# Value weights loaded in eight fp32 parts between the first input tiles, with four waits and orders moved

## The edit

The value weights come as eight fp32 parts of 512 KB by plain DMAs on the queue of SyncE, between tile loads 0 to 4, into a buffer of their own, and VectorE casts each part to bf16. The value products of the first three tiles are done part by part, each tile in PSUM of its own (one more pair of banks, `xw[1]`, is used). TensorE starts with 56 matmuls on the identity whose results are not used. ScalarE runs one `Ln` at its start. Tile turns move into the value products of the tile before. The first score product of a sequence moves into its last value tile; ScalarE's wait for stored keys moves behind the first copies of the attention stage; the first three ring loads wait for a late key; the casts of the down weights go four at a time instead of three; the casting loads of the query and key weights begin at tile 7 instead of 4.

```diff
-    wv_in = nc.dram_tensor("wvt", [128, 8, D], F32, kind="ExternalInput").ap()
+    wv_in = nc.dram_tensor("wvt", [8, 128, D], F32, kind="ExternalInput").ap()
...
+    pvx = [pvk1, pvk0, xw[1]]
...
     def sync_program(e):
-        for i in range(NXR):
+        for i, first, last in ((0, 0, 0), (1, 0, 1), (2, 1, 4), (3, 4, 7), (4, 7, 8)):
             sync_x(e, i)
+            for c in range(first, last):
+                e.dma_start(out=wvf[:, c * 1024:(c + 1) * 1024], in_=wv_in[c]).then_inc(wv1_ld[c], 16)
         e.dma_start(out=bvb[:], in_=bv_in).then_inc(bv_ld, 16)
+        for i in range(5, NXR):
+            sync_x(e, i)
...
                 if o == 7:
+                    e.wait_ge(k_sq, s * 64 + 57)
                     for i in range(3):
                         sync_ring(e, s * 64 + i)
...
+    def pe_first(e, n):
+        for _ in range(n):
+            e.matmul(out=pw[1][:, 0:128], lhsT=ident[:], rhs=ident[:], start=True, stop=True)
+
+    def pe_values_piece(e, i, c):
+        e.wait_ge(x_placed, i + 1)
+        e.wait_ge(wv_cast, c + 1)
+        for hf in range(2):
+            ins = e.matmul(out=pvx[i][:, hf * 512:(hf + 1) * 512],
+                           lhsT=xq[0][:, c * 512 + i * 128:c * 512 + (i + 1) * 128],
+                           rhs=wv1[:, c * 1024 + hf * 512:c * 1024 + (hf + 1) * 512],
+                           start=(c == 0), stop=(c == 7), skip_group_check=True)
+        if c == 7:
+            ins.then_inc(v_mm, 1)
...
         if s == 0:
-            for i in range(30):
-                if i < 28:
-                    pe_turn(e, i)
-                if i >= 2:
-                    pe_values(e, 0, (i - 2) // 4, (i - 2) % 4)
+            pe_first(e, 56)
+            pe_turn(e, 0)
+            pe_values_piece(e, 0, 0)
+            pe_turn(e, 1)
+            pe_values_piece(e, 0, 1)
+            pe_values_piece(e, 0, 2)
+            for c in range(3):
+                pe_values_piece(e, 1, c)
+            pe_values_piece(e, 0, 3)
+            pe_values_piece(e, 1, 3)
+            pe_turn(e, 2)
+            for c in range(4):
+                pe_values_piece(e, 2, c)
+            for c in range(4, 8):
+                for i in range(3):
+                    pe_values_piece(e, i, c)
+                if c == 5:
+                    pe_turn(e, 3)
+            for i in range(3, 28):
+                pe_values(e, 0, i // 4, i % 4, i + 1 if i < 27 else None, 8 if i < 8 else 4)
             pe_fold(e)
...
-        pe_values(e, s, 7, 3)
+        pe_values(e, s, 7, 3, at=12, unit=64 * s)
...
             if b == 0:
-                pe_s1(e, n0)
                 pe_s5(e, n0)
...
+                e.activation(out=first_ln[:], in_=epsv[:, 0:1], func=AF.Ln)
...
-            e.wait_ge(kb_set, s + 1)
-            e.wait_ge(mt_st, 16)
-            for i in range(2):
-                e.wait_ge(kc_st[i], 16 * 4 * (s + 1))
...
+            if i == 0 and b == 0:
+                e.wait_ge(kb_set, s + 1)
+                e.wait_ge(mt_st, 16)
+                for k in range(2):
+                    e.wait_ge(kc_st[k], 16 * 4 * (s + 1))
             act_e11(e, n)
...
+    def dve_cast(e, c):
+        e.wait_ge(wv1_ld[c], 16)
+        e.tensor_copy(out=wv1[:, c * 1024:(c + 1) * 1024], in_=wvf[:, c * 1024:(c + 1) * 1024]).then_inc(wv_cast, 1)
...
                 for i in range(NT):
+                    if i == 5:
+                        dve_values(e, 0, 0, 0)
                     dve_stat_x(e, i)
+                    if i == 5:
+                        dve_values(e, 0, 0, 1)
+                    elif 5 < i < 31:
+                        dve_values(e, 0, (i - 3) // 4, (i - 3) % 4)
                     dve_nmr_x(e, i)
+                    if i == 5:
+                        dve_values(e, 0, 0, 2)
+                    for c in {1: (0,), 2: (1, 2, 3), 3: (4, 5, 6), 4: (7,)}.get(i, ()):
+                        dve_cast(e, c)
...
-                    if i >= 4:
-                        dve_values(e, 0, (i - 4) // 4, i % 4)
...
-        e.dma_start(out=wv1[:].rearrange("d (c k) -> d c k", c=8), in_=wv_in).then_inc(wv1_ld, 16)
...
-                if s == 1:
-                    for h in range(3 * o, 3 * o + 3):
+                if s == 1 and o < 6:
+                    for h in range(4 * o, 4 * o + 4):
                         e.dma_start(out=wd_d[h], in_=wd_in[h]).then_inc(wd_cast, 16)
```

More of the change, by code:

```diff
@@ L87, in build_nc @@
     epsv = sb("epsv", [128, 2], F32)
+    first_ln = sb("first_ln", [128, 1], F32)
     bqk = sb("bqk_s", [128, 16], F32)
@@ L145, in build_nc @@
             wks = sb("wks", [128, 8192], BF16, al2)
+        with contextlib.ExitStack() as al2:
+            wvf = sb("wvf", [128, 8192], F32, al2)
         stag = [sb(f"stag{i}", [128, 7168], BF16, al) for i in range(2)]
@@ L243, in sem @@
         return sems.enter_context(nc.semaphore(name))
-    ident_zero, consts_set, small_ld = sem("ident_zero"), sem("consts_set"), sem("small_ld")
+    consts_set, small_ld = sem("consts_set"), sem("small_ld")
     bv_ld = sem("bv_ld")
-    wv1_ld, wv2_ld, wv_st = sem("wv1_ld"), sem("wv2_ld"), sem("wv_st")
+    wv1_ld = [sem(f"wv1_ld{i}") for i in range(8)]
+    wv_cast = sem("wv_cast")
+    wv2_ld, wv_st = sem("wv2_ld"), sem("wv_st")
     wv1b_ld = sem("wv1b_ld")
-    wq_ld, wk_ld = sem("wq_ld"), sem("wk_ld")
+    wqk_ld = sem("wqk_ld")
     mt_ld, mt_st = sem("mt_ld"), sem("mt_st")
@@ L272, in build_nc @@
     bt_cut = sem("bt_cut")
-    nrm_ln, nrm_ex, bet_set, ub_set, cm_set = sem("nrm_ln"), sem("nrm_ex"), sem("bet_set"), sem("ub_set"), sem("cm_set")
+    nrm_set, bet_set, ub_set, cm_set = sem("nrm_set"), sem("bet_set"), sem("ub_set"), sem("cm_set")
     cb_set, cm_mm, gs_set, kb_set = sem("cb_set"), sem("cm_mm"), sem("gs_set"), sem("kb_set")
@@ L619, in pe_turn, with pe_values @@
         ins.then_inc(x_turned, 1)
-    def pe_values(e, s, pos, j):
+    def pe_first(e, n):
[11 more added lines that the diff above has]
+            ins.then_inc(v_mm, 1)
+    def pe_values(e, s, pos, j, turn=None, at=None, unit=None):
         g = VORD[s][pos]
@@ L628, in pe_values @@
             e.wait_ge(x_placed, i + 1)
-            e.wait_ge(wv1_ld, 16)
         elif j == 0:
@@ L639, in pe_values @@
             e.wait_ge(k_sq, s * 64 + 8 * pos - 2 + 2 * j)
+        elif s == 0 and i < 5:
+            e.wait_ge(v_ev, i - 2)
         elif i >= 2:
@@ L647, in pe_values @@
             for c in range(8):
+                if turn is not None and 8 * hf + c == at:
+                    pe_turn(e, turn)
+                if unit is not None and 8 * hf + c == at:
+                    pe_s1(e, unit)
                 ins = e.matmul(out=pvk[j % 2][:, hf * 512:(hf + 1) * 512],
@@ L728, in pe_fold @@
                 e.wait_ge(bqk_cast, 1)
-                e.wait_ge(wq_ld, 16 * 8)
-                e.wait_ge(wk_ld, 16 * 8)
+                e.wait_ge(wqk_ld, 16 * 16)
             for ee in range(8):
@@ L1113, in tensor_program @@
     def tensor_program(e):
-        e.wait_ge(consts_set, 1)
+        e.wait_ge(consts_set, 2)
         for s in range(NSEQ):
@@ L1238, in act_program @@
                 for i in range(NT):
+                    if 0 < i < 4:
+                        act_place(e, i)
                     if i + 1 < NT:
                         act_rs_x(e, i + 1)
-                    if i < 28:
+                    if i == 0 or 4 <= i < 28:
                         act_place(e, i)
@@ L1260, in act_program @@
             e.wait_ge(stat_mm, (s + 1) * 8)
-            e.activation(out=norms[:], in_=pst[:, 0:32], func=AF.Ln, bias=epsv[:, 0:1]).then_inc(nrm_ln, 1)
-            e.wait_ge(nrm_ln, s + 1)
-            e.activation(out=norms[:], in_=norms[:], func=AF.Exp, scale=0.5).then_inc(nrm_ex, 1)
-            e.wait_ge(kb_set, s + 1)
-            e.wait_ge(mt_st, 16)
-            for i in range(2):
-                e.wait_ge(kc_st[i], 16 * 4 * (s + 1))
+            e.activation(out=norms[:], in_=pst[:, 0:32], func=AF.Ln, bias=epsv[:, 0:1]).then_inc(nrm_set, 1)
+            e.wait_ge(nrm_set, 2 * s + 1)
+            e.activation(out=norms[:], in_=norms[:], func=AF.Exp, scale=0.5).then_inc(nrm_set, 1)
             for b in range(NB):
@@ L1406, in dve_values @@
         t = 4 * VORD[s][pos] + j
+        src = pvx[n] if n < 3 else pvk[j % 2]
         e.wait_ge(v_mm, n + 1)
@@ L1409, in dve_values @@
             e.wait_ge(bv_ld, 16 * (s + 1))
-        e.tensor_tensor(out=v[:, t * 1024:(t + 1) * 1024], in0=pvk[j % 2][:, :], in1=bvb[:],
+        e.tensor_tensor(out=v[:, t * 1024:(t + 1) * 1024], in0=src[:, :], in1=bvb[:],
                         op=ALU.add).then_inc(v_ev, 1)
@@ L1498, in dve_bound @@
         e.wait_ge(bet_set, s + 1)
-        e.wait_ge(nrm_ex, s + 1)
+        e.wait_ge(nrm_set, 2 * s + 2)
         e.scalar_tensor_tensor(out=kbias[:], in0=norms[:], scalar=1.02, in1=betas[:],
@@ L2026, in gpsimd_program @@
     def gpsimd_program(e):
-        e.dma_start(out=wv1[:].rearrange("d (c k) -> d c k", c=8), in_=wv_in).then_inc(wv1_ld, 16)
```

(14 more changed lines are left out.)

## What the kernel has to compute

```python
def _L0_attn_ref(t, W_qkv, b_qkv):
    qkv = jnp.einsum('bnd,ed->bne', t, W_qkv) + b_qkv
    Q, K, V = qkv[:, :, :D_K], qkv[:, :, D_K:2 * D_K], qkv[:, :, 2 * D_K:]
    scores = jnp.einsum('bqd,bkd->bqk', Q, K) / jnp.sqrt(jnp.float32(D_K)).astype(Q.dtype)
    attn = jax.nn.softmax(scores, axis=-1)
    return jnp.einsum('bqk,bkv->bqv', attn, V)

def _L0_ffn_ref(x, w_gate, w_up, w_down):        # weights int32 times 1/127
    gate = jnp.einsum('bsd,hd->bsh', x, wg)
    up = jnp.einsum('bsd,hd->bsh', x, wu)
    return jnp.einsum('bsh,dh->bsd', _silu(gate) * up, wd)

# x: (16, 4096, 1024) fp32, D = 1024, hidden 3072
x = x + _layernorm(_L0_attn_ref(_layernorm(x, axis=-1), L0_attn_W_qkv, L0_attn_b_qkv), axis=-1)
x = x + _layernorm(_L0_ffn_ref(_layernorm(x, axis=-1), L0_ffn_w_gate, L0_ffn_w_up, L0_ffn_w_down), axis=-1)
```

## The kernel as it stood

| | |
|---|---|
| time, median of 3 | 3952.84 us (lowest 3951.94) |
| profiled execution | 3952.88 us, span 3951.4 us on the slowest core (3948.1 to 3951.4) |
| TensorE matmul busy | 3906.3 us, 99% |
| VectorE / ScalarE / GpSimd busy | 2201.5 us, 56% / 1392.0 us, 35% / 243.6 us, 6% |
| DMA | 639.40 MB, mean 162 GB/s |
| mean granted TensorE clock, slowest core | 0.999 |

### Profiler output for the unedited kernel

One profiled execution on the slowest core, in us unless ns is written; L12 is line 12 of the kernel. 1 busy time (PEld: TensorE's weight loads), 2 busy tenths in 40 slices (PEclk: granted clock), 3 DMA queues, 4 the chain that ended last, 5 costly groups with the idle time before them and its releaser, 6 DMA issues.

```text
span 3951.4 us, 60700 instructions; the slowest of 8 cores (3948.1 to 3951.4 us)
## 1 busy us (share of the span) xinstructions
PE 3906.3 (99%) x18694; PEld 1785.0 (45%) x18694; DVE 2201.5 (56%) x3408; ACT 1392.0 (35%) x2507; POOL 243.6 (6%) x356
## 2 busy tenths in 40 slices
PE   7999999999999999999999999999999999999998
PEld 3444444444444444444444444444444444444443
DVE  5476555655556665656555445464646455454645
ACT  5565252524323441505051332323232323323231
POOL 1000000000000001010101040000000000000000
PEclk9999999999999999999999999999999999999999
DMA  9655455545556766574857654545454545454451
GB/s 235 195 189 169 155 168 160 167 154 171 154 160 131 164 148 199 149 201 148 203 161 181 219 145 162 148 151 160 139 169 119 181 117 182 123 163 143 155 165 70
DMA packets 308834, 639.40 MB, mean 162 GB/s; under 512 B 147696, under 2 KB 166128, under 8 KB 304944
## 3 DMA queue, kind: packets, MB, share of 16 engines
q1 hardware_dynamic: 260240, 476.38, 41.7%
q0 software_dynamic: 48288, 159.14, 14.0%
HBM read 471.87 MB, written 162.53 MB: 161 GB/s over the span
## 4 chain that ended last, share of the span: by engine, by line
PE 97%; DMA 1%; DVE 0%; issue 0%; ACT 0%; POOL 0%; DVEq 0%; SPq 0%; ACTq 0%; POOLq 0%
PE xw L853 22%; PE pvk L648 5%; PE pvk L677 5%; PE xw L928 4%; PE xw L984 4%; PE xw L955 4%; PE yv L945 4%; PE xw L974 4%; PE yv L965 4%; PE yv L936 4%; PE xw L825 3%; PE xw L836 3%; PE yv L780 3%; PE xw L801 3%; PE yv L790 3%; PE xw L772 3%
## 5 line engine op out<-in xcount | busy, mean ns | idle before, releaser
L853 PE MATMUL xw<-v,p 128*128 128x512 bf16 x4096 | 891.2, 379 | 0.0
L853 PEld LDWEIGHTS xw<-v,p 128*128 128x128 bf16 x4096 | 400.1, 98 | 481.4
L1547 DVE TENSOR_TENSOR xw<-xw,s 128x512 f32<-128x512 f32 x352 | 246.2, 700 | 429.8 <-PE xw L984 312.0
L1169 ACT ACTIVATE yv<-xw 128x512 f32<-128x512 f32 x352 | 205.2, 583 | 530.1 <-PE xw L928 231.0
L1541 DVE TENSOR_TENSOR yv<-xw,s 128x512 f32<-128x512 f32 x352 | 244.5, 695 | 241.5 <-PE xw L825 194.4
L1791 DVE SCALAR_TENSOR_TENSOR hact<-xw,silu 128x512 bf16<-128x512 f32 x192 | 132.8, 692 | 312.6 <-ACT silu L1328 312.4
L1564 DVE TENSOR_TENSOR acc<-acc,p 128x1024 f32<-128x1024 f32 x248 | 301.6, 1216 | 4.6 <-ACT p L1180 3.6
L1161 ACT ACTIVATE s<-yv 128x512 f32<-128x512 f32 x352 | 210.5, 598 | 192.2 <-PE yv L1044 81.6
L1322 ACT ACTIVATE silu<-yv 128x512 bf16<-128x512 f32 x192 | 114.8, 598 | 364.4 <-PE yv L936 364.3
L648 PE MATMUL pvk<-wv,xq 128*128 128x512 bf16 x1024 | 228.2, 380 | 0.0
L1200 ACT ACTIVATE st_z<-st_z,zeps 128x1 f32<-128x1 f32 x64 | 19.0, 297 | 559.3 <-DVE st_z L1596 559.3
(11 more groups left out here) (204 smaller groups left out, 5354.9 us busy)
## 6 DMA issues: line engine op xcount, KB each, us to landing
ring<-wc_d SPq DMA_DIRECT2D x192, 512.0 KB, 4.3
ring<-wc_d SPq DMA_DIRECT2D x192, 384.0 KB, 3.3
ring<-kc_d SPq DMA_DIRECT2D x128, 512.0 KB, 4.7
ring<-kc_d SPq DMA_DIRECT2D x128, 384.0 KB, 3.6
tt<-t SPq DMA_DIRECT2D x64, 512.0 KB, 5.1
z_d<-tt POOLq DMA_DIRECT2D x64, 512.0 KB, 3.5
tt<-z_d SPq DMA_DIRECT2D x64, 512.0 KB, 3.5
out<-tt POOLq DMA_DIRECT2D x63, 512.0 KB, 3.7
```

Of the source, the lines that this page charges most:

```text
L853: return e.matmul(out=xw[j % 2][:, hf * 512:(hf + 1) * 512], lhsT=p[:, ti * 1024 + j * 128:ti * 1024 + (j + 1) * 128], rhs=v[:, ti * 1024 ...
L1547: e.tensor_tensor(out=pw[i], in0=px[i], in1=s5[i][:], op=ALU.add).then_inc(wb_set, 1)
```

## Forecast, written ahead of the run

The prediction took TensorE to bound the kernel, with only idle time to win: 14 us less at the start and 1.5 us less in the middle, 3952.8 - 15.5 = 3937 us, range 3930 to 3946.

## Measured

New time over old: 0.998, so close to no change.

The changed kernel takes 3944.0 us (3943.25 to 3945.58) beside 3951.9 us for the kernel before. In some executions of any of these kernels the cores of a die run at a lower clock and take longer, so every time of a kernel here is the median of its other runs. The ratio is 0.998, with a 95% interval of 0.9971 to 0.9988: about 8 us or 0.2% faster. The time lies in the range given, but the gain is half of the forecast one (15.5 us).

The account below looks back on a forecast made before the run.

Parts of the forecast that it names:

- TensorE as the bound, idle time as the only thing to win: Whole kernel: TensorE is busy 3906.3 of 3951.4 us, so the change can win only from 45.1 us of idle time.
- The loads: Start: five tiles and the weights, 6.8 MB, come in order at 290 to 340 GB/s; last part lands at 22.5 to 26.5 us.
- The step that failed: Start: cast of about 1 us and six matmuls (1.3 us) end the third value tile at 25 to 29 us, 13 to 17 earlier.
- the steady 3.45 us per tile: Start of the kernel before: first value tile takes 4.34 us, the next 3.45 us each, three done near 42.5 us.
- the forecast's own sum: Whole kernel: 14 us less at the start and 1.5 us less in the middle, 15.5 us in all.
- VectorE's burst behind the third tile: Before the sixth tile is normalised: VectorE has three value tiles to add, and TensorE loses 1 to 3 us.
- The later parts: Middle of the kernel: the moved score product and key wait give back about 1.5 us of small waits.
- The rival way: Start: plain loads reach only about 200 GB/s, last part lands at 36 us, later loads collide, some 3956 us; no separate chance.

## Review

### Why the forecast gain was twice the measured one

**The main cause.** The forecast gain was 15.5 us, the measured one is 8.0 us. The kernel became faster because the value products of the first three tiles start while the weights are still landing: three value tiles are done at 34.24 us instead of 42.48 us, and everything behind them moves forward by 6.8 us. With the new start kept, and the later parts of the change put back (the first score product, ScalarE's wait for stored keys, the first ring loads and the casts of the down weights), the kernel took 3945.0 us beside 3951.9 us before and 3944.0 us with the whole change: 6.9 of the 8 us are the start. The bytes do not come faster: counted by what is read, the loads ran at 299 GB/s beside 283 GB/s before. No run separates the work by parts from the order of the loads. Before, the weights had landed at 24.4 us, but TensorE's first product came only at 30.3 us, behind the turn of the third tile, which had landed at 24.6 us; by these rows up to 5.9 us, an estimate, might have been won by loading and turning that tile in better order alone.

**TensorE as the bound, idle time as the only thing to win.** Right. Of 45.1 us of idle time, 27.3 us lay ahead of three turns at the start. Wherever TensorE ran without waits its pace is unchanged (379 ns for one 512-column product in the page of both kernels), and behind the start the lead is carried along.

**The loads: 6.8 MB at 290 to 340 GB/s, last part landed at 22.5 to 26.5 us.** Right, at the late end: 306 GB/s between 10 and 20 us, 336 GB/s between 20 and 30 us, and the last part landed at 26.3 us. The reading behind it was off. The forecast took 202 to 286 GB/s for the rate with the cast, but these figures count the casting load by the 2.1 MB that it writes and not by the 4.2 MB that it reads.

**The step that failed: "its cast of about 1 us and six last matmuls end the third value tile at 25 to 29 us".** The third value tile ended at 34.24 us. The cast takes 0.69 us and what follows it is as short as forecast (31.95 us to 34.24 us), but the cast began 5.6 us after its data had landed. The forecast added durations behind the landing and did not follow the order of the programs. VectorE casts the last part after a normalisation step of the fifth tile; this step waits for ScalarE's square root; ScalarE first places the fourth tile, which TensorE turns only after the products with the sixth part; and those stand behind the late turn of the third tile. Turning tiles 2 and 3 earlier on TensorE, with nothing else moved, brought the last cast from 31.95 to 27.3 us and the kernel from 3944.0 to 3941.7 us, 2.3 us less. So the term that was too small is the time between the landing of the last part and its cast: nothing in the sum, 5.6 us in the trace. The Trainium skill, page "PSUM — Partial Sum Buffer", section "Engine vs sequencer instructions", says that the queues of ScalarE, VectorE and GpSimd are strictly first in, first out. VectorE's idle time of 2.77 us up to 31.82 us, with the last part landed since 26.3 us, agrees with that.

**Left out of the forecast: TensorE's half clock.** The forecast priced the products by the steady 3.45 us per tile. On the slowest core the granted clock was 0.50, 1.2 instead of 2.4 GHz, from 9.4 to 23 us, after TensorE had been idle from 7.2 us, and 14 products took 6.03 us. With more dummy matmuls in the gaps (160 instead of 56 on the identity, their results unused) the clock was still 1.00 there, 12 products took 2.75 us, the third tile's turn came at 19.67 instead of 23.14 us, and the kernel took 3941.3 us, 2.7 us less. The cores of the unedited changed kernel show the same price: where the clock was back before 20 us instead of at 23 us, the turn came at 20.49 us and the core ended at 3939.7 instead of 3942.0 us. The kernel before already showed this pace: its first value tile took 4.34 us and the next ones 3.45. The Trainium skill, page "TensorE: Matmul & The Clock Gate", section "What's actually happening", says that the throttled clock is the default state and activity releases it. The 56 dummy matmuls, which begin at 12 per us and end at 21 per us, agree.

**The two causes are not a sum.** Both cures together (third and fourth tile turned early, and the added dummy matmuls) gave 3942.6 us, no more gain than either alone; this kernel ran on another chip, where the kernel before took 3952.1 us. The clock then fell again at 23 to 25 us on four of the eight cores, behind a wait for the fourth tile, and those cores ended at 3940.1 to 3940.9 us beside 3938.0 to 3938.9 us on the other four. With one cure alone, the cores without such a late fall ended at 3938.0 to 3939.5 us, so also there the second cure adds little: both shorten the same chain. So of the missing 7.5 us some 2.5 us can be had by either cure. About 1 us is in the forecast's own sum, which takes 14 us for the start where the middle of its terms, 15 us earlier and 2 us lost, gives 13. The rest is not shown by a run; by the traces with both cures it is set by the tile loads, the chain through statistics, square root and turn, and the clock behind each wait. A kernel with that chain shortened as well (cast and first addition ahead of the waiting step) took 3942.3 us, no clear difference. How far the start could go without any fall of the clock was not measured on all cores at once.

**VectorE's burst behind the third tile (three value tiles to add at once), 1 to 3 us of loss for TensorE.** Right: two waits of 1.0 us together.

**The later parts (score product and key wait moved), 1.5 us.** Right in kind, somewhat large: the waits of 1.0 and 0.8 us are gone, but with the later parts put back the kernel lost only 1.0 us. In the profiled execution of the kernel before, these waits were on cores 1, 3 and 5; the others had only about 0.2 us there. What they cost is what the slowest core has of them in a run.

**The rival way, loads at 200 GB/s and 3956 us.** It fell with the load rates above, and its 200 GB/s for the mix rested on the same count of written bytes. Ring loads and down-weight casts did not collide either: TensorE's longest wait behind the first stage is 0.3 us.

### What to carry over

When work is to start as its data lands, add up not only the durations behind the landing but the order of every engine's program: the last piece is free only when each in-order engine has got past what stands ahead of it, and a step that waits for another engine should not stand ahead of one whose data is there. Piecewise work at the start of a kernel leaves gaps, and here the clock fell behind them on every core, so price such products at the slow pace (here 0.43 instead of 0.22 us from one 512-column product to the next) and look at all cores, as the slowest sets the time. Two cures for the same wait need not add up. And before two load rates are compared, see whether they count the same bytes: a load that casts fp32 to bf16 is counted here at half of what it reads.

### What the hardware showed unexpectedly

- The cast in the load cost no bandwidth that these traces show. Between 10 and 20 us, with all eight cores loading, the view gives 306 GB/s for plain fp32 loads and 166 GB/s for the kernel with the casting load, at the same DMA share (1.01 in both). But 1.33 MB of the latter's 1.66 MB are the casting load, counted in bf16; counted in the fp32 that is read they are 2.66 MB, which makes 299 GB/s.
- The granted clock in the records is not all: without the first dummy matmuls it reads 1.00 from the start, and 14 products still took 5.89 us. In the kernel before it reads 1.00 as well, and the first value tile took 4.34 us instead of 3.45. The pace of the matmuls themselves is the safer reading at the start of a kernel.
- With turns early and the added dummy matmuls, the same program on eight cores had its clock fall on four of them and not on the others. On core 4 TensorE had waited 2.73 us ahead of the turn at 23.74 us, on core 5 1.51 us; but core 1, with 1.95 us busy between 20 and 24 us, kept 1.00, and core 0, with 1.91 us, did not. What decides it is left open by these runs.
